# Storing expert results in groups of four blocks instead of eight

### What does this kernel compute?

```python
def _L0_ffn_ref(...):                       # h: layer-normed tokens
    probs = softmax(h @ router_w.T)         # 64 experts
    top_vals, top_idx = lax.top_k(probs, 8) # 8 experts a token, weights normalised
    ...
    g, u = split(h @ wgu.T)                 # each expert: 256 -> 2 * 64
    eo = (silu(g) * u) @ wd.T               # 64 -> 256
    ...                                     # weighted sum of the 8, plus a shared expert
x = x + 0.5 * ffn(layernorm(x))
x = x + attn(layernorm(x))
x = x + 0.5 * ffn(layernorm(x))
```

### Which lines change?

One store of eight blocks (8 KB a partition, 1 MB) becomes two stores of four blocks (4 KB a partition, 512 KB), each issued when its own group is evicted. Four semaphores, one for each group that `eo` holds, take the place of two; all waits for a store follow. The size of `eo` and the order of everything else stay.

```diff
-        eo_out = [sem(f"eo_out{i}") for i in range(2)]
+        eo_out = [sem(f"eo_out{i}") for i in range(4)]
...
-            def store_oct(n, o):
-                g = n * OCTS + o
-                sp.wait_ge(ea_used, 2 * (g + 1))
-                sp.wait_ge(eb_used, 2 * (g + 1))
-                sp.dma_start(e_out[n % 2][o * OB * P:(o + 1) * OB * P, :].rearrange("(p j) c -> p j c", j=OB),
-                             eo[:, g % 2, :, :]).then_inc(eo_out[g % 2], GOLD)
+            def store_quad(g):
+                n, o, j = g // QUADS, g % QUADS // 2, QB * (g % 2)
+                sp.wait_ge(ea_used, g + 1)
+                sp.wait_ge(eb_used, g + 1)
+                dst = e_out[n % 2][o * OB * P:(o + 1) * OB * P, :].rearrange("(p j) c -> p j c", j=OB)
+                sp.dma_start(dst[:, j:j + QB, :], eo[:, g // 2 % 2, j:j + QB, :]).then_inc(eo_out[g % 4], GOLD)
...
-                    if q % 2:
-                        o = n * OCTS + q // 2 - 1
-                        if o >= n // 2 * 2 * OCTS:
-                            store_oct(o // OCTS, o % OCTS)
+                    g = n * QUADS + q
+                    if g % PAIR_Q >= 2:
+                        store_quad(g - 2)
                 elif kind == "end":
-                    store_oct(step[1] + 1, OCTS - 1)
+                    store_quad((step[1] + 2) * QUADS - 2)
+                    store_quad((step[1] + 2) * QUADS - 1)
...
             def evict_e(g):
                 act.wait_ge(ea_full, g + 1)
                 if g >= 4:
-                    act.wait_ge(eo_out[g // 2 % 2], GOLD * (g // 4))
+                    act.wait_ge(eo_out[g % 4], GOLD * (g // 4))
```

More of the change, by code:

```diff
@@ L471, in _ @@
                         elif h == 0:
-                            sp.wait_ge(eo_out[0], GOLD * OCTS)
+                            for k in range(2):
+                                sp.wait_ge(eo_out[k], GOLD * OCTS)
                         if h or n % 2:
@@ L536, in gather @@
             def gather(n):
-                for p in range(2):
-                    pool.wait_ge(eo_out[p], GOLD * (n + 1) * OCTS // 2)
+                for k in range(4):
+                    pool.wait_ge(eo_out[k], GOLD * (n + 1) * OCTS // 2)
                 scatters = n // 2 * 2 + 2
@@ L621, in attend @@
                         if b == 1:
-                            act.wait_ge(eo_out[1], GOLD * OCTS)
+                            for k in range(2, 4):
+                                act.wait_ge(eo_out[k], GOLD * OCTS)
                     if c:
@@ L761, in evict_e @@
                 if g >= 4:
-                    dve.wait_ge(eo_out[g // 2 % 2], GOLD * (g // 4))
+                    dve.wait_ge(eo_out[g % 4], GOLD * (g // 4))
                 else:
```

### Where does the old version spend its time?

One profiled execution on the slowest core, in us unless ns is written; L12 is line 12 of the kernel. 1 busy time (PEld: TensorE's weight loads), 2 busy tenths in 40 slices (PEclk: granted clock), 3 DMA queues, 4 the chain that ended last, 5 costly groups with the idle time before them and its releaser, 6 DMA issues.

```text
span 1762.0 us, 27190 instructions
## 1 busy us (share of the span) xinstructions
PE 1144.6 (65%) x7648; PEld 931.3 (53%) x7656; DVE 894.2 (51%) x2467; ACT 544.9 (31%) x1081; POOL 1043.9 (59%) x1041
## 2 busy tenths in 40 slices
PE   4305428989998899755527664788899888870000
PEld 4204327878877777632413443677788777760000
DVE  5664252323345577658686585432333555643333
ACT  3302204434543443330311312343444434430000
POOL 2177777772057655077757777777500776627776
PEclk8656659999999999967667786898999989995555
DMA  9969989999999999444425334899999999973443
GB/s 390 421 271 350 376 310 321 392 374 336 319 336 356 326 321 318 178 118 142 142 76 167 132 131 150 297 373 344 347 310 317 365 363 347 355 278 115 113 113 104
DMA packets 170828, 479.89 MB, mean 272 GB/s; under 512 B 34304, under 2 KB 104384, under 8 KB 141888
## 3 DMA queue, kind: packets, MB, share of 16 engines
q1 hardware_dynamic: 105984, 218.04, 34.5%
q0 software_dynamic: 50880, 159.45, 26.2%
q10 hardware_dynamic: 13824, 100.67, 16.6%
HBM read 247.34 MB, written 230.69 MB: 271 GB/s over the span
## 4 chain that ended last, share of the span: by engine, by line
PE 32%; POOL 19%; DMA 17%; issue 11%; DVE 11%; SPq 7%; ACT 2%; POOLq 0%; ACTq 0%; DVEq 0%
PE bank L1083 13%; POOL gat L549 12%; PE bank L1104 8%; POOL z_sorted L532 7%; DMA wdn<-in_w_dn_dram 7%; SPq L405 6%; PE bank L1068 5%; DMA z_rows<-zr 3%; DMA e_out<-eo 3%; DVE X L777 2%; DMA gat<-e_out,idx 1%; PE bank L1177 1%; PE bank L1127 1%; PE bank L1092 1%; DMA gat<-z_rows 1%
## 5 line engine op out<-in xcount | busy, mean ns | idle before, releaser
L549 POOL DMA_INDIRECT gat<-e_out,idx x512 | 524.8, 1025 | 488.7 <-issue 332.0
L532 POOL DMA_INDIRECT z_sorted<-gat,idx x448 | 442.9, 989 | 202.7 <-issue 135.4
L1083 PE MATMUL bank<-wgu,zT 128*128 x3072 | 415.7, 291 | 18.7 <-DVE hid L755 12.9
L1083 PEld LDWEIGHTS bank<-wgu,zT 128*128 128x128 f32 x3072 | 381.4, 202 | 85.0 <-issue 84.7
L777 DVE SCALAR_TENSOR_TENSOR X<-gat,w,X 128x256 f32<-128x256 f32 x512 | 248.1, 485 | 161.6 <-DMA gat<-e_out,idx 143.7
L1104 PE MATMUL bank<-wdn,hT 64*128 64x256 f32 x1536 | 227.3, 415 | 70.3 <-DMA wdn<-in_w_dn_dram 42.2
L766 DVE COPY eo<-bank 128x512 f32<-128x512 f32 x192 | 132.7, 691 | 241.6 <-PE bank L1104 145.6
L592 ACT ACTIVATE zT<-bank 128x512 f32<-128x512 f32 x384 | 209.0, 596 | 73.1 <-PE bank L1068 64.2
L1068 PE MATMUL bank<-ident,rows 128*128 128x128 f32 x1536 | 203.1, 276 | 23.2 <-DMA rows<-z_sorted 23.2
L1104 PEld LDWEIGHTS bank<-wdn,hT 64*128 64x128 f32 x1536 | 140.4, 192 | 112.1 <-issue 91.7
L602 ACT ACTIVATE eo<-bank 128x512 f32<-128x512 f32 x192 | 114.7, 597 | 261.1 <-PE bank L1104 156.6
(11 more groups left out here) (160 smaller groups left out, 931.4 us busy)
## 6 DMA issues: line engine op xcount, KB each, us to landing
rows<-z_sorted ACTq DMA_DIRECT2D x96, 1024.0 KB
e_out<-eo SPq DMA_DIRECT2D x96, 1024.0 KB
wdn<-in_w_dn_dram SPq DMA_DIRECT2D x768, 64.0 KB
z_sorted<-eo POOLq DMA_DIRECT2D x12, 2048.0 KB, 37.1
z_sorted<-eo SPq DMA_DIRECT2D x12, 2048.0 KB, 24.3
wgu<-in_w_gu_dram SPq DMA_DIRECT2D x8, 1024.0 KB, 19.5
gat<-e_out,idx POOLq DMA_INDIRECT x512
z_sorted<-gat,idx POOLq DMA_INDIRECT x448
```

The lines of the kernel that those rows point to most:

```text
L532: pool.indirect_dma_start(z_sorted[n % 2], bass.IndirectOffsetOnAxis(idx[:, n % 2, j, k:k + 1], 0), scatter_from(n, j, j + 1).rearrange("p ...
L549: pool.indirect_dma_start(gat[:, slot * HALF_K + r, :], None, e_out[n % 2], bass.IndirectOffsetOnAxis(idx[:, n % 2, j, k:k + 1], 0), bound ...
L1083: mm = nc.tensor.matmul(bank[GU][:, j * P:(j + 1) * P], zT[:, j, kc, :], wgu[:, kc * P:][:, bass.ds(e[j], P)], start=(kc == 0), stop=(kc = ...
```

### What were the times without the change?

| | |
|---|---|
| time, median of 3 runs | 1780.0 us (1773.76 to 1783.52) |
| the profiled execution | 1763.85 us, span 1762.0 us |
| busy share: TensorE / VectorE / ScalarE / GpSimd | 65% / 51% / 31% / 59% |
| DMA packets and bytes of the whole span | 170828, 479.89 MB |
| DMA queue of SyncE (weights, stores of results and others) | 105984 packets, 218.04 MB, 34.5% of the 16 engines' span |
| DMA queue of ScalarE (rows of the blocks) | 13824 packets, 100.67 MB, 16.6% |
| DMA share, GB/s, TensorE busy, in 290 to 380 us | 1.00, 376, 80.40 of 90 us |
| the same in 380 to 480 us | 0.97, 338, 96.04 of 100 us |
| the same in 1440 to 1545 us | 1.01, 349, 90.65 of 105 us |
| start of a group's down matmuls to the next one's, without a stall (1127.13 and 1131.27 us in the chain) | 4.14 us |
| share of the chain of waits: store `e_out<-eo` / weights `wdn` / SyncE's issue of weights | 3% / 7% / 6% |

### What did the forecast say?

The prediction took the block stretches as bound by TensorE, nine tenths busy, alternating with stalls on full DMA engines. It summed 1780 - 13 (store waits) - 5 (last stores) + 8 (SyncE issue) = 1770 us, range 1748 to 1797.

### What happened to the run time?

Run time went down by 3.3%.

The changed kernel took 1718.66 us (median of 4 runs, 1715.27 to 1722.95) against 1777.54 us for the kernel before (1773.76 to 1783.52). The ratio is 0.9667, with a 95% interval of 0.9629 to 0.9705: 3.3% faster, and outside the forecast range of 1748 to 1797 us.

The account below looks back on a forecast made before the run.

Parts of the forecast that it names:

- where the change acts: The two stretches of block work, about 264 to 740 us and 1112 to 1557 us, TensorE nine tenths busy, DMA full.
- much of it comes back as wait for weights: Block stretches: with bytes the same and engines full, only a quarter of the store's 53 us is gained, 13 us.
- the waits that end with a store: Block stretches: the store's share of the whole chain of waits, 3%, 53 us, of which 13 us was taken as gain.
- weights would stand behind 0.5 MB instead of 1 MB: Weight queue: a group's weights stand behind 0.5 MB and not, every second time, behind 1 MB; no separate time given.
- the waits of the evictions for stores: Evictions: waits for old stores, 58.0 us on ScalarE and 53.2 on VectorE, mostly disappear as first groups leave 4.1 us earlier.
- the last stores: End of each block stretch: the last store is half as large, saving 2 to 3 us twice, 5 us together.
- SyncE's issue: SyncE's nearly full queue: 96 more stores at 0.53 us each, 51 us, of which a sixth, 8 us, was counted.
- The strongest way to a slower kernel: SyncE's issue really limits late weights: half of 51 us reaches the path, no store waits kept, 1800 us; slower 0.28.

### Why was the prediction wrong?

**The main cause.** In the kernel before, 1 MB of results is stored and 1 MB of rows is loaded every second group, often within about a microsecond of each other, and down weights are issued right behind. In one such place a weight load arrived 13.08 us after its issue, and TensorE stood 5.20 us. Stores of 512 KB, one a group, spread this burst, and the weights are in time: waits for weights before the down matmuls went from 42.2 us to none, and all idle time before them from 70.3 to 53.3 us. With the 1 MB stores untouched and only the weights issued one group earlier, in the second stretch alone, the kernel took 1747.96 us against 1775.41 us, and that stretch went from 456.0 to 435.4 us, where the change brought it to 426.4 us. With the 1 MB stores untouched and only the rows loaded in halves, the kernel took 1744.08 us against 1772.29 us.

**Right: where the change acts.** The prediction put it into the two stretches of block work, where TensorE is nine tenths busy beside busy DMA engines. Of the 47.0 us between the profiled spans, 17.5 us lie in the first and 29.6 us in the second.

**Wrong, the step that failed: "much of it comes back as wait for weights".** The prediction priced the change by the waits that end with a store (53 us of the chain), and let three quarters of them return as waits for weights, because the bytes are the same and the engines full. That kept 13 us. The waits for weights did not grow, they went; they were the thing that the change removed. The prediction even named their cause, that weights would stand behind 0.5 MB instead of 1 MB, and gave it no term in the sum. The DMA engines were not full in the sense that mattered: in the second stretch they moved 339 GB/s before and 363 GB/s after, on the same bytes. A busy share of 0.96 did not mean that no more could be moved.

**Wrong in kind: the waits of the evictions for stores.** They were real, 58.0 us on ScalarE in the second stretch, but cost little. With every 512 KB piece issued one group later those waits were 84.0 us, and the kernel took 1723.36 us, nearly as fast as the changed one's 1718.66 us. With a third buffer of results in the second stretch the waits were gone, and the kernel took 1769.73 us against 1775.38 us, a ratio whose interval (0.9923 to 1.0019) includes no change. A share of 3% in the chain of waits was no measure of what removing it gives, since without it TensorE stood at least as long before the down matmuls (46.5 us in that stretch against 35.5 us, put down to weights or to nothing that the profile shows).

**Not priced: the clock.** After a stall of 5.20 us eight down matmuls took 2.08 us in place of 1.13 us, at a granted clock of 0.50, 1.2 and not 2.4 GHz. In the second stretch the granted clock rose from 0.95 to 1.00, and the same 3182 matmuls were busy for 15.3 us less; in the first stretch it rose from 0.96 to 0.99, for 9.6 us. So of the 47.1 us that the two stretches lost, 24.9 us are matmuls at the higher clock and 22.2 us are idle time. The Trainium skill, in "TensorE: Matmul & The Clock Gate", section "HAM oscillation — how this bites in real kernels", describes this: waits for a transfer between bursts of matmuls bring the clock down, and the next burst starts slow. This trace agrees, with 2.08 us after the gap of 5.20 us and 1.13 us without one.

**Too large: the last stores.** 5 us were counted for the smaller last stores. From the last down matmul of the first stretch to the first one of the second it took 383.8 us before and 382.8 us after, and from the last one to the end 178.9 us both times: 1 us.

**Too large: SyncE's issue.** 96 more stores were counted with 8 us on the path, because the queue seemed nearly full: 8.4 us from store to store, as long as two groups take TensorE. But it kept that pace because TensorE set it; in the second stretch of the kernel before SyncE waited 81.8 us for TensorE to free a weight buffer. In the changed kernel it issues the stores (0.534 us each, the median) and still waits 47.0 us there, and its issue of weights fell from 6% to 1% of the chain. The strongest way to a slower kernel, SyncE's issue as the limit behind the late weights, is refuted by that.

**What the gain doesn't come from.** Both pieces of 512 KB issued together where the 1 MB store was, with all four semaphores, took 1781.35 us, ratio 1.0068 (1.0029 to 1.0108). So neither the smaller packets nor the finer semaphores help by themselves; the even spacing does. With the even spacing kept and both pieces awaited together the kernel took 1728.36 us, ratio 0.9791 (0.9710 to 0.9872), so the separate release seems to add a part on top of it, about a third of the gain by the ratios, whose size the noise leaves open.

**What stays open.** How the burst makes the weights late is settled only in part. It is not their place behind 1 MB in their own queue alone: with the 1 MB stores moved to the queue of the rows the kernel took 1793.80 us and waited 56.1 us for weights. In that queue, too, 512 KB a group was better (1765.22 us), but far from the 1718.66 us with the same pieces in the weights' queue, and why it cost 46.6 us more is not explained. In both of these kernels stores also left a fixed 0.42 us behind loads of rows, and no run keeps the moment and changes the queue alone. The Trainium skill, in "DMA: Bandwidth & Descriptors", section "Queues, rings and completion order", says that the write that signals a transfer's end lands only after every earlier write of that DMA engine, across its queues. That would make the weights wait for stores and rows in either queue. The waits for weights with the stores in either queue (42.2 and 56.1 us) agree with it as far as they go, and no run isolates it.

### What carries over to other kernels?

Where small transfers that are issued shortly before their use share the DMA engines with large ones, look at what is issued just before the late one: spreading the large transfers evenly, or issuing the small ones one step earlier, was worth 1.6% to 3.3% here with no byte saved. Don't price a wait by its share of the chain of waits; ask which wait comes next on the same engine, and whether the engine that waits had slack. A stall of TensorE can cost more than its length, since the matmuls behind it may run slower (2.08 us in place of 1.13 us here).

### What did the runs show of the hardware?

- With the same bytes spread evenly, the DMA engines moved 7% more a microsecond over the second stretch (339 and 363 GB/s), at a busy share that rose only from 0.96 to 0.99.
- Where and when a store is issued matters in a way that I had not expected: with 512 KB stores the kernel took 1718.66 us when they were in the weights' queue and 1765.22 us when they were in the rows' queue, every second one right behind a load of rows.
- TensorE waited longer for weights with no stores of results in their queue (56.1 us) than with 1 MB stores before them in it (42.2 us).
- The same 3182 matmuls were busy for 407.28 us in one kernel and 392.00 us in the other, at a granted clock of 0.95 and 1.00.
